# The turned mask: added by VectorE in the second pass, with values three steps behind their scores

**Profiler page.** The page is one execution under the profiler, slowest core; times in us unless marked ns, Lnnn a source line. Parts: engine busy times, 40 slices in busy tenths (PEclk is TensorE's granted clock), DMA queues, the critical chain, the costliest instruction groups (busy, mean ns, idle before and its releaser), DMA issues.

```text
span 464.6 us, 6760 instructions
## 1 busy us (share of the span) xinstructions
PE 420.0 (90%) x2320; PEld 327.5 (71%) x2320; DVE 268.6 (58%) x800; ACT 138.3 (30%) x278; POOL 130.6 (28%) x170
## 2 busy tenths in 40 slices
PE   5776998988899779899999989999999999899996
PEld 2443654445598667788889878787878888678884
DVE  3699799999786763533553445445454243464442
ACT  3544455442244302422242323122231221111010
POOL 2463754549354315888400000000000000000000
PEclk9999999989999997999999999999999999999999
DMA  5797112201142416363503041200200000000001
GB/s 199 226 362 212 35 51 75 63 0 62 57 134 90 130 38 214 120 210 120 193 28 121 29 151 45 55 27 28 76 1 22 5 24 0 24 1 20 5 23 47
DMA packets 21986, 38.55 MB, mean 83 GB/s; under 512 B 5800, under 2 KB 9640, under 8 KB 21056
## 3 DMA queue, kind: packets, MB, share of 16 engines
q1 hardware_dynamic: 19888, 31.10, 20.8%
q0 software_dynamic: 1776, 6.95, 4.3%
q10 hardware_dynamic: 288, 0.07, 0.1%
HBM read 25.29 MB, written 8.39 MB: 72 GB/s over the span
## 4 chain that ended last, share of the span: by engine, by line
PE 62%; DVE 21%; issue 8%; ACT 4%; DMA 3%; SPq 2%; POOL 1%; DVEq 0%; ACTq 0%
PE bank L1240 58%; PE bank L1250 3%; DVE less L899 1%; DVE mx L1037 1%; DVE cT L854 1%; DVE delay_terms L928 1%; DVE qp L854 1%; DVE less L886 1%; ACT qp L622 1%; DVE expc L902 1%; DMA q_turn<-qp 1%; DVE vsum L905 1%; DVE top L893 1%; DVE wts L911 1%; SPq L440 1%
## 5 line engine op out<-in xcount | busy, mean ns | idle before, releaser
L1037 DVE TENSOR_REDUCE mx<-bank 128x4 f32<-128x512 f32 x64 | 43.7, 689 | 62.4 <-PE bank L1240 62.2
L1240 PEld LDWEIGHTS bank<-vx,ET 128*128 128x128 f32 x512 | 67.3, 192 | 4.4
L802 ACT ACTIVATE ET<-bank 128x512 f32<-128x512 f32 x64 | 38.1, 596 | 106.1 <-PE bank L1240 106.1
L1240 PE MATMUL bank<-vx,ET 128*128 128x119 f32 x512 | 67.0, 272 | 0.0
L498 POOL TENSOR_TENSOR var_eps<-mv,eps 128x1 f32<-128x1 f32 x8 | 1.5, 190 | 196.5 <-DVE mv L850 196.5
L1240 PE MATMUL bank<-never,ident_bf 128*128 128x512 bf16 x128 | 50.6, 395 | 6.8 <-DVE mx L1037 5.9
L1240 PE MATMUL bank<-MA,qp 128*128 128x512 f32 x192 | 49.3, 402 | 1.7 <-DVE X L1128 1.7
L1240 PE MATMUL bank<-MB,WQ 128*128 128x512 f32 x192 | 48.7, 402 | 1.7 <-DVE WQ L854 1.5
L1240 PEld LDWEIGHTS bank<-MB,WQ 128*128 128x128 f32 x192 | 35.0, 188 | 10.2 <-DVE WQ L854 3.0
L1240 PEld LDWEIGHTS bank<-MA,qp 128*128 128x128 f32 x192 | 34.6, 188 | 9.0 <-DVE X L1128 2.5
L1240 PE MATMUL bank<-qst,kst 100*128 100x512 f32 x64 | 38.3, 598 | 0.0
(11 more groups left out here) (147 smaller groups left out, 733.0 us busy)
## 6 DMA issues: line engine op xcount, KB each, us to landing
qst<-q_turn SPq DMA_DIRECT2D x96, 64.0 KB, 2.0
q_turn<-qp SPq DMA_DIRECT2D x4, 1024.0 KB, 4.2
kst<-k_turn SPq DMA_DIRECT2D x96, 32.0 KB, 1.8
ctx_s<-in_ctx SPq DMA_DIRECT2D x8, 256.0 KB, 2.9
X<-in_x SPq DMA_DIRECT2D x8, 256.0 KB, 3.5
spectra<-spectra SPq DMA_DIRECT2D x16, 128.0 KB, 2.4
ctx_s<-in_ctx_turned SPq DMA_DIRECT2D x8, 256.0 KB, 2.7
k_turn<-kp SPq DMA_DIRECT2D x4, 512.0 KB, 2.8
```

Of the source, the lines that this page charges most:

```text
L802: a.activation(ET[:, s % 4, :, :], bank[:, LESS_RING[s % 2], :], ACT.Exp, scale=DH ** -0.5).then_inc(probs, 1)
L1037: v.reduce_max(mx[:, b % 2, :, r, 2 * half:2 * half + 2].rearrange("p e j -> p j e"), max_bank(b, n).rearrange("p (j e s) -> p j e s", j=2 ...
L1240: return t.matmul(o, l, r, start=start, stop=stop)
```

**Old kernel.**

- profiled execution, time: 466.43 us
- profiled execution, span: 464.6 us
- granted TensorE clock, mean: 0.985
- busy over the span: TensorE, VectorE, ScalarE: 420.0, 268.6, 138.3 us
- busy from 200 to 400 us: TensorE, VectorE, ScalarE: 193.3, 87.0, 53.1 us
- granted clock from 200 to 400 us: 1.00
- mask products in both passes (`never`, L1240): 128 of 390 ns in the median, from 159.4 to 390.9 us
- exponentials (L802): 64, from 175.7 us to 391.6 us

**Computes.**

```python
q, k, v = norm(x) @ w_q.T, ctx @ w_k.T, ctx @ w_v.T        # four heads share one group of k and v
scores = einsum('bghnd,bgsd->bghns', q, k) / 16 ** 0.5
scores = where(mask, scores, finfo.min)
out = einsum('bghns,bgsd->bghnd', softmax(scores), v)
x = x + tanh(g_xattn[1]) * out @ w_out.T
x = x + tanh(g_ffn[1]) * experts(norm(x))                  # 64 experts of rank 16, top 16 by the router
```

**Modification.** VectorE adds the turned mask while it moves the scores from the bank to `ET`, and ScalarE takes the exponentials in place there; the mask product of the second pass is gone from TensorE. A bank is free for the next scores once the addition has read it. The values stand three steps behind their scores instead of two, and the work that follows from them (`attended`, the turned attention, its two parts, the output projection and its addition) moves one step on.

```diff
@@ -37,6 +37,7 @@
 STACK = TOP_ROW + 4
 HELD = 2
 VALUES = 6
+LAG = 3
 
 EXPERTS, TOPK, RANK = 64, 16, 16
 KR = EXPERTS * RANK
@@ -234,7 +235,7 @@
         stacked, maxima_in = [sems(f"stacked{r}_") for r in (0, 1)], sems("maxima_in")
         q_away, k_away = sem("q_away"), sem("k_away")
         score_mm, row_max, mT_mm, mT_high, mT_low = (sem(n) for n in ("score_mm", "row_max", "mT_mm", "mT_high", "mT_low"))
-        less_mm, probs, av_mm = (sem(n) for n in ("less_mm", "probs", "av_mm"))
+        less_mm, less_masked, probs, av_mm = (sem(n) for n in ("less_mm", "less_masked", "probs", "av_mm"))
         inv_den, att_set, aT_mm, aT_high, aT_low, o_mm = (
             sem(n) for n in ("inv_den", "att_set", "aT_mm", "aT_high", "aT_low", "o_mm"))
 
@@ -796,12 +797,10 @@
                     s = GROUPS * b + gr
                     if m > 0 and gr == 0:
                         turned_gated_high(m - 1, 1)
-                    if s >= 4:
-                        act.wait_ge(av_mm, s - 3)
-                    act.wait_ge(less_mm, s + 1)
-                    a.activation(ET[:, s % 4, :, :], bank[:, LESS_RING[s % 2], :], ACT.Exp,
+                    act.wait_ge(less_masked, s + 1)
+                    a.activation(ET[:, s % 4, :, :], ET[:, s % 4, :, :], ACT.Exp,
                                  scale=DH ** -0.5).then_inc(probs, 1)
-                    if gr == 3 and b:
+                    if gr == 4 and b:
                         attention_high_part(b - 1)
                     if max_turn(s) is not None:
                         minus_maxima(max_turn(s))
@@ -1165,6 +1164,13 @@
                 dve.wait_ge(o_mm, b + 1)
                 v.tensor_tensor(X[:, b, :], bank[:, SPARE, :], X[:, b, :], ALU.add).then_inc(x_new[2][b % 2], 1)
 
+            def masked_less(s):
+                dve.wait_ge(less_mm, s + 1)
+                if s >= 4:
+                    dve.wait_ge(av_mm, s - 3)
+                v.tensor_tensor(ET[:, s % 4, :, :], bank[:, LESS_RING[s % 2], :].rearrange("p (j n) -> p j n", j=HPG),
+                                never[:, 1, :].unsqueeze(1).broadcast_to([P, HPG, S]), ALU.add).then_inc(less_masked, 1)
+
             dve.wait_ge(moe_scale_set, 1)
             for b in range(B):
                 m = b - MIXED
@@ -1172,15 +1178,16 @@
                     s = GROUPS * b + gr
                     if s and max_ahead(s - 1):
                         row_maxima(*max_ahead(s - 1))
-                    if gr == 2 and b:
+                    masked_less(s)
+                    if gr == 3 and b:
                         attended(b - 1, 1)
-                    if gr == 6:
+                    if gr == 7:
                         attended(b, 0)
                     if max_turn(s) is not None:
                         maxima_low(max_turn(s))
                     if m > 0 and gr == 0:
                         turned_gated_low(m - 1, 1)
-                    if gr == 4 and b:
+                    if gr == 5 and b:
                         attention_low_part(b - 1)
                     if b < 2 * (PAIRS - 2) and b % 2 == 0 and gr in AHEAD_ROWS:
                         turned_rows_set(b + 4 + AHEAD_ROWS[gr])
@@ -1198,12 +1205,13 @@
                         if gr == 7:
                             turned_gated_low(m, 0)
                             gated(m, 1)
-                    if gr == 7 and b:
-                        add_attention(b - 1)
+                    if gr == 0 and b >= 2:
+                        add_attention(b - 2)
                     if m >= -1 and gr == 5:
                         moe_stats(m + 1)
                     if m >= -1 and gr == 7:
                         moe_rows_set(m + 1)
+            add_attention(B - 2)
             turned_gated_low(MIXED - 1, 1)
             attended(B - 1, 1)
             experts_low(MIXED)
@@ -1485,11 +1493,10 @@
                 if gr == 0:
                     pe.wait_ge(maxima_in[b % HELD], 64 * (b // HELD) + 64)
                 if s >= 2:
-                    pe.wait_ge(probs, s - 1)
+                    pe.wait_ge(less_masked, s - 1)
                 elif s == 1:
                     pe.wait_ge(x_new[1][0], PAIRS + 1)
-                mm(o, ident_bf[:], never[:, 1, :].unsqueeze(1).broadcast_to([P, HPG, S]), stop=False)
-                mm(o, kst[attn_rows, b % HELD, gr // 2, gr % 2, :], qst[attn_rows, b % HELD, gr // 2, :], False, True).then_inc(less_mm, 1)
+                mm(o, kst[attn_rows, b % HELD, gr // 2, gr % 2, :], qst[attn_rows, b % HELD, gr // 2, :]).then_inc(less_mm, 1)
 
             def attend(s):
                 b, gr = s // GROUPS, s % GROUPS
@@ -1535,7 +1542,7 @@
                 elif m == MIXED:
                     pe.wait_ge(mT_low, B)
                 elif m == MIXED + 1:
-                    pe.wait_ge(probs, STEPS)
+                    pe.wait_ge(less_masked, STEPS)
                 else:
                     pe.wait_ge(hT_low, 2 * (m - 2) + 2)
                 transposes(rows_bank(m), moe_rows(m)).then_inc(xT_mm[3], 1)
@@ -1621,20 +1628,21 @@
                 for gr in range(GROUPS):
                     s = GROUPS * b + gr
                     scores_less_max(s)
-                    if s >= 2:
-                        attend(s - 2)
+                    if s >= LAG:
+                        attend(s - LAG)
                     if max_turn(s) is not None:
                         turned_maxima(max_turn(s))
-                    if gr == 3 and b:
+                    if gr == 4 and b:
                         turned_attention(b - 1)
                     for item in ahead_items(b, gr):
                         ahead_mm(*item)
                     if b >= MIXED:
                         experts_between(b - MIXED, gr)
-                    if gr in (5, 6) and b:
-                        output_projection(b - 1, (2 * gr - 10, 2 * gr - 9))
+                    if gr in (6, 7) and b:
+                        output_projection(b - 1, (2 * gr - 12, 2 * gr - 11))
                     if max_ahead(s):
                         scores_for_max(*max_ahead(s))
+            attend(STEPS - 3)
             attend(STEPS - 2)
             experts_out(MIXED - 1, (4, 5))
             attend(STEPS - 1)
```

**Estimate beforehand.** The prediction took TensorE's issue to set the pace in the second pass: 470.8 us before, less 15 for 64 mask products, plus 7 for stalls, gives 462.8 us. It expected 463 us, 8 times in 10 between 453 and 470.

**Effect.** Change in run time: +3.0%.

The changed kernel takes 479.32 us in the median of four runs (478.73 to 481.56); the kernel before took 468.21 us beside it. Of the four runs of the kernel before (463.72, 465.64, 470.78 and 470.89 us) the last two lie in a slower state, over 1.5% above the fastest, and the ratio leaves them out: 1.0303, with a 95% interval from 1.027 to 1.0336. That is slower by 3%, or some 14 us. The profiled execution took 479.18 us with a span of 477.4 us, against 464.6 us before.

The account below looks back on a forecast made before the run.

Parts of the forecast that it names:

- 7 for stalls: Second pass: charge for TensorE waiting on VectorE work behind the addition, at batches' last and first steps; 7 us in all.
- What bounds the kernel: TensorE's issue: Second pass: TensorE sets the pace, idle only 6.7 us from 200 to 400 us; a removed matmul counts by issue step.
- 64 mask products removed give 15 us: TensorE, second pass: each mask product of 512 columns is worth about 0.235 us, though recorded as 0.39; 15 us gained.
- The addition takes 0.69 us: VectorE, second pass: 64 additions of 128x512 from the bank, about 0.69 us each, 44 us in all; room on average.
- The stall in a batch's last step, 1.3 us four times, and 0.5 in the first steps of three batches: Second half's last steps: gated rows' low half ready about 2.3 us in, needed at 1.05; first steps lose some 0.5 each.
- The third step of lag covers the longer way to the values: Second pass: values three steps behind their scores leave time for the longer way through VectorE's addition; no separate size given.
- The strongest way to slower, about 478 us: Addition delays TensorE in nearly all 32 mixed steps: 15 us lost, 7.5 gained in first 32; slower by over 2%: 0.07.

**Why the prediction was wrong.**

The main cause: the exponentials stand at the head of ScalarE's step and now wait for VectorE's addition, so everything behind them in ScalarE's list comes late, and with it what VectorE makes of that and TensorE waits for. With the exponentials alone moved to the end of ScalarE's step the kernel took 468.3 us instead of 479.3, a ratio of 1.0062 to the kernel before instead of 1.0303. That takes away four fifths of the loss (2.4 of 3.0%), some 11 us. TensorE's waits for VectorE fell by 6.5 of these (33.0 to 26.5 us from 172 to 415 us); those at the turn (transposition) of the maxima alone fell by 6.2, and the others nearly cancel. Some of the 11 us may be gained by that place with or without an addition: the first four batches took 92.1 us, 4.6 less than in the kernel with neither product nor addition, where the exponentials stood at the head. A kernel with the exponentials last and no addition wasn't tried.

The forecast was 463 us (453 to 470), most likely within 2%; 479.3 us lie above the range. The sum was 470.8 us for the kernel before, less 15 for the products, plus 7 for stalls. The 470.8 was itself some 4 us high: beside the later runs the kernel before took 466.8 and 466.3 us in the median, so the forecast change of -8 us stands against a measured one of some +14. Point by point:

- *What bounds the kernel: TensorE's issue.* Half right. With the product taken away and nothing in its place, steps without a wait became shorter by 0.22 to 0.24 us, as forecast for one product (0.235). But TensorE's 6.7 us of idle time from 200 to 400 us did not mean that it alone set the pace; chains through ScalarE and VectorE ended only just before TensorE asked for their results.
- *"64 mask products removed give 15 us."* This term failed by 10 us. With the product taken away and nothing in its place the kernel gained 5.1 us (465.96 to 460.89); the five of TensorE's waits on VectorE that grew most rose by 7.0 us. The product's time had covered those chains.
- *The addition takes 0.69 us.* Right: 0.68, 43.6 us in all. VectorE had the room: with addition and exponentials both at the end of their steps, and the same 306 us of VectorE's work, the kernel took 466.3 us, as the kernel before.
- *The stall in a batch's last step, 1.3 us four times, and 0.5 in the first steps of three batches.* Right in mechanism and near in size: 1.1 to 1.5 us in each of the four last steps and 0.5 to 0.9 in the three first ones, 7.4 us in all for the waits on the low half of the gated rows, where 7 were charged (0.5 us before). Not charged was the sum with the experts' output (`X`), which VectorE also makes behind an addition: up to the last score it stalled TensorE three times by 1.7 to 1.8 us, 5.2 in all, against twice and 1.7 in all before.
- *"The third step of lag covers the longer way to the values."* This is the main step that failed. No wait of TensorE in the second pass was ended by the exponentials, with three steps of lag or with two, but the values are not the only work behind them. ScalarE takes its list in order: the high parts of the projections and of the maxima, which TensorE needs within the same step, waited too. ScalarE's 148.7 us of idle time ahead of the exponentials, all ended by the addition, point to it, though they don't measure it: with an addition of 64 columns they were still 128.9 us, in a kernel of 467.2. The measure is the 11 us that went when the exponentials alone were moved. The charge of 7 us counted VectorE's list and left ScalarE's out. Most of the loss fell in the first four batches, where 7.5 us were to be gained: they took 105.7 us instead of 98.0.
- *The strongest way to slower, about 478 us.* Its time came near, by another road, so its nearness is luck. It saw the second half lose 15 us net, as additions delay TensorE in nearly every step, and the first half gain 7.5; the profiled executions show the second half 3.2 us longer up to the last score and the first half 7.7 us longer.

Part of those 7.7 us is TensorE's clock. From 160 to 280 us the granted clock was 0.93, against 0.97 before: more of the stretch at the level of 1.2 GHz. One such fall shows in the timeline right behind two waits of 1.80 and 1.53 us. From 240 to 244 us TensorE was busy for 1.30 us of 4 at a granted clock of 1.00; from 244 to 248 us the clock was 0.58, and eight value products took 1.89 us instead of 1.05. The stalls stood ahead of it, but no run held the clock apart from the stalls. An estimate from the clock alone, 0.04 of 120 us, puts its share at 4.8 us or less. Executions with the same mean clock say that it isn't the main part: at 0.974 the changed kernel took 479.2 and 479.5 us and the one with the exponentials last 469.3 to 471.6, at 0.978 they took 478.7 and 467.4 to 471.2. Some 9 of the 11 us between these two kernels remain.

The Trainium skill, "PSUM — Partial Sum Buffer", section "Engine vs sequencer instructions", says that the queues of ScalarE, VectorE and GpSimdE are strict FIFO. The trace agrees: ScalarE waited 2.54 us with the exponentials at the head, then did them at 239.84 us and the high part of the projection, whose products were done at 238.89 us, only at 240.85.

What stays open: a kernel with the addition late in the second half alone and the exponentials last wasn't tried, nor one with the addition alone moved to the end of VectorE's step, so it isn't shown what each place costs alone. The shortest halves, from different kernels, are 92.1 and 112.8 us, so each half seems to want another place.

**What to carry to other kernels.**

When an operation moves to another engine, follow the list of every engine that waits for it, not only that of the engine that gets it: an instruction at the head of an in-order list passes its new wait on to all that stands behind it. If its result is needed only steps later, try it at the end of its step; here that move alone was worth 11 us of 479. And before counting the time freed on the busiest engine, look at what it waits for next: of some 15 us taken off TensorE here 5 reached the end.

**What the runs showed of the hardware.**

Exponentials of 128x512 took 631 ns from `ET` and 596 ns from the bank, 35 ns more from the on-chip tile than from the accumulation bank. The Trainium skill, "Perfetto Trace Analysis", section "Optimizing Scalar/DVE Operations", puts ScalarE's access overhead at about 93 ns for SBUF and 51 ns for PSUM, 42 ns more; the measured 35 ns agree in direction and about in size.

VectorE's addition of 128x64 from the bank took 215 ns and that of 128x512 took 681 ns: an eighth of the columns at a third of the time.
